# Four graph layers on one core: the last layer's merge fed with raw rows in place of finished edge states

### What does this kernel compute?

```python
dst = jnp.minimum((100000 * jax.random.uniform(key3, (50000,)) ** 2.0).astype(jnp.int32), 99999)
...
h = jnp.maximum(_layernorm(x), 0.0); x = x + _L0_gnn_ref(h, ...)
h = jnp.maximum(_layernorm(x), 0.0); x = x + _L1_gnn_ref(h, ...)
h = jnp.maximum(_layernorm(x), 0.0); x = x + _L2_gnn_ref(h, ...)
h = jnp.maximum(_layernorm(x), 0.0); x = x + _L3_gnn_ref(h, src, dst, W, bias)

def _L3_gnn_ref(feature, src, dst, W, bias):
    src_all, dst_all = concat(src, arange(n)), concat(dst, arange(n))
    inv_sqrt_deg = rsqrt(maximum(segment_sum(ones, dst_all, n), 1))[:, None]
    h = (feature * inv_sqrt_deg) @ W.T
    agg = segment_sum(h[src_all], dst_all, n)
    return relu(agg * inv_sqrt_deg + bias)
```

### Which lines change?

The scans, the projection and `state` leave the last layer. All chunks of gathered rows, own rows and state rows now lie side by side in one large tile, `terms`, kept for the whole layer; the state rows are stored to DRAM in the layer before it and read back, where ScalarE used to copy them within the core. A step multiplies the three raw parts (96 columns, as many as before) by a one-hot, and adds the result in PSUM at its node column's place in a window of 32 columns. The one-hots are now made on ScalarE (a Square of a difference for each step, a Relu for each 8 steps). VectorE finishes 8 columns at a time (sum, scale, bias, relu plus state, clear, put over the base row), after masking the state rows of 49 chunks. A block has 16 steps. Its chunk number, and the number of node columns that must have been finished, are read from the plan at run time: TensorE reads four lists for a block where it read one.

```diff
-STEP = 14
-COLS = 16
-WIDE = COLS - STEP + 1
-ACCS = 33
+STEP = 16
 HOTS = 2
+PARTS = 3
+UNIT = 8
+WINDOW = 32
...
-        k.bank = [ctx.enter_context(nc.psum_tensor(f"bank{n}", [P, 512], F32)) for n in range(8)]
+        k.banks = ctx.enter_context(nc.psum_tensor("banks", [P, 8 * 512], F32))
+        k.bank = [k.banks[:, n * 512:(n + 1) * 512] for n in range(8)]
...
+    order.settle(dve.tensor_copy(plan.unit[:], k.step_node[:]))
+    order.note(dve.tensor_scalar(plan.outs[:], plan.unit[:], WINDOW - 1, 7, ALU.bitwise_and, ALU.logical_shift_left))
+    order.settle(dve.tensor_scalar(plan.unit[:], plan.unit[:], UNIT.bit_length() - 1, None, ALU.arith_shift_right))
+    order.note(dve.tensor_scalar(plan.unit[:], plan.unit[:], 1.0, None, ALU.add))
...
+    order.settle(dve.tensor_scalar(plan.chunk[:, 1, :], plan.chunk[:, 0, :], 9, None, ALU.logical_shift_left))
+    order.note(dve.tensor_tensor(plan.rows[:, 0, :], plan.rows[:, 0, :], plan.chunk[:, 1, :], ALU.add))
+    order.note(dve.tensor_scalar(plan.chunk[:, 0, :], plan.chunk[:, 0, :], 1.0, None, ALU.add))
+
+    order.settle(dve.tensor_copy(plan.steps[:], plan.lasts[:]))
+    order.settle(dve.tensor_scalar(plan.steps[:], plan.steps[:], STEP.bit_length() - 1, None, ALU.arith_shift_right))
+    dve.tensor_scalar(plan.steps[:], plan.steps[:], 1.0, None, ALU.add).then_inc(k.planned.sem, 1)
...
-                        act.activation(flat(k.state[:, bass.ds(c.n, 1), :]),
-                                       x3[:, c.place, :, :].rearrange("p q f -> p (q f)"), ACT.Copy)
...
+                        if c.again:
+                            dve.wait_ge(*k.state_stored[c.place].at(c.uses))
...
+                    for c in turn.late(1):
+                        sp.wait_ge(*k.e_ln.centred.at(c.n + 1))
+                        sp.dma_start(edge_rows(k.state_rows, 0, c.n), x3[:, c.place, :, :].rearrange("p q f -> p (q f)")
+                                     ).then_inc(k.state_stored[c.place].sem, 16)
...
+        terms = sb("terms", [P, NC * WIDTH + SPAN])
...
         with nc.Block() as block:
             @block.gpsimd
             def _(pool):
...
+                def arrive(c):
+                    pool.wait_ge(*k.gathered[c % SLOTS].at(c // SLOTS + 1))
+                    pool.sem_inc(k.arrived.sem, 1)
+
+                for c in range(NC):
+                    for q in range(Q):
+                        pool.indirect_dma_start(out=term(c, 0)[:, q * F:(q + 1) * F], out_offset=None, in_=k.t3,
+                                                in_offset=bass.IndirectOffsetOnAxis(ap=k.table_index[:, c * Q + q:c * Q + q + 1], axis=0)
+                                                ).then_inc(k.gathered[c % SLOTS].sem, 16)
+                    if c:
+                        arrive(c - 1)
+                arrive(NC - 1)
 
             @block.scalar
             def _(act):
...
+                act.wait_ge(*k.lists_loaded.at(8))
+                act.wait_ge(*k.prepared.at(1))
+                act.activation(node_isd[:], node_isd[:], ACT.Sqrt, bias=one[:], scale=1.0).then_inc(k.node_rooted.sem, 1)
+                act.wait_ge(*k.turned_used.at(1))
+                parts = -(-k.STEPS // UNIT)
+                for part in range(parts + 1):
+                    if part < parts:
+                        if part >= 2:
+                            act.wait_ge(*k.hot_half.at(part - 1))
+                        for n in range(part * UNIT, min((part + 1) * UNIT, k.STEPS)):
+                            last = act.activation(squares[:, n % STEP, :], count[:], ACT.Square, bias=targets[:, n:n + 1], scale=-1.0)
+                        last.then_inc(k.squared.sem, 1)
+                    if part:
+                        first, b = (part - 1) * UNIT, (part - 1) * UNIT // STEP
+                        at = slice(first % STEP, first % STEP + min(UNIT, k.STEPS - first))
+                        if b >= HOTS:
+                            act.wait_ge(*k.merged.at(b - HOTS + 1))
+                        act.wait_ge(*k.squared.at(part))
+                        act.activation(hot[:, b % HOTS, at, :], squares[:, at, :], ACT.Relu, bias=one[:], scale=-1.0
+                                       ).then_inc(k.hot_half.sem, 1)
 
             @block.tensor
             def _(pe):
-                state = k.state_padded[:]
-                pe.wait_ge(*k.shifted.at(1))
+                pe.wait_ge(*k.lists_loaded.at(8))
                 for g in range(k.PLANS):
-                    last = pe.transpose(steps[g // 4][:, g % 4 * P:(g % 4 + 1) * P], k.step_ends[:, g, :], k.ident[:])
+                    last = pe.transpose(k.banks[:, g * P:(g + 1) * P], shifted[:, g * P:(g + 1) * P], k.ident[:])
                 last.then_inc(k.turned.sem, 1)
-                pe.wait_ge(*k.lists_loaded.at(4))
                 pe.wait_ge(*k.turned_used.at(1))
...
+                for bank in k.bank:
+                    pe.matmul(bank, zeros[:, 0:P], zeros[:], start=True, stop=True)
+                pe.sem_inc(k.drained.sem, WINDOW // UNIT)
+                for b in range(k.BLOCKS):
+                    steps = min(STEP, k.STEPS - b * STEP)
+                    moving = load_list(pe, f"row{b}", rows[b:b + 1, 0:steps], (NC - 1) * WIDTH + SPAN - F)
+                    out = load_list(pe, f"out{b}", outs[b:b + 1, 0:steps], (WINDOW - 1) * P)
+                    arrived = pe.value_load(chunk[b:b + 1, steps - 1:steps], min_val=1, max_val=NC)
+                    free = pe.value_load(unit[b:b + 1, steps - 1:steps], min_val=1, max_val=UNITS)
+                    pe.wait_ge(k.masked.sem, arrived)
+                    pe.wait_ge(k.arrived.sem, arrived)
+                    pe.wait_ge(k.drained.sem, free)
+                    pe.wait_ge(*k.hot_half.at(b * STEP // UNIT + -(-steps // UNIT)))
+                    for n in range(steps):
+                        data = terms[:, bass.ds(moving[n], WIDTH)].rearrange("p (t m) -> p t m", t=PARTS)[:, :, 0:F]
+                        last = pe.matmul(k.banks[:, bass.ds(out[n], PARTS * F)].rearrange("p (t f) -> p t f", t=PARTS),
+                                         hot[:, b % HOTS, n, :], data, start=False, stop=True,
+                                         skip_group_check=True)
+                    last.then_inc(k.merged.sem, 1)
 
             @block.vector
             def _(dve):
                 order = k.dve
...
                 order.enter(dve)
...
+                order.note(dve.memset(zeros[:], 0.0))
+                order.note(dve.memset(one[:], 1.0))
+                order.settle(dve.memset(terms[:, NC * WIDTH:], 0.0))
+                dve.sem_inc(k.prepared.sem, 1)
+                dve.wait_ge(*k.lists_loaded.at(8))
+                order.settle(dve.tensor_scalar(is_end[:], k.inv_sqrt_deg[:].rearrange("p c q -> p (c q)"), 0.0, None, ALU.is_gt))
                 dve.wait_ge(*k.turned.at(1))
                 for g in range(0, k.PLANS, 4):
                     width = min(4, k.PLANS - g) * P
-                    order.settle(dve.tensor_copy(targets[:, g * P:g * P + width], steps[g // 4][:, 0:width]))
+                    order.settle(dve.tensor_copy(targets[:, g * P:g * P + width], k.bank[g // 4][:, 0:width]))
                 dve.sem_inc(k.turned_used.sem, 1)
...
+                for c in range(NC):
+                    dve.wait_ge(*k.own_loaded[c % SLOTS].at(c // SLOTS + 1))
+                    at = term(c, 2).rearrange("p (q f) -> p q f", f=F)
+                    dve.tensor_tensor(at, at, spread(is_end[:, c * Q:(c + 1) * Q], Q, F), ALU.mult).then_inc(k.masked.sem, 1)
+                dve.wait_ge(*k.node_rooted.at(1))
+                order.settle(dve.reciprocal(node_isd[:], node_isd[:]))
+                for u in range(UNITS):
+                    place, c, half = u % (WINDOW // UNIT), u // 2, u % 2
+                    sums = k.banks[:, place * UNIT * P:(place + 1) * UNIT * P].rearrange("p (n w) -> p n w", w=P)
+                    nodes = slice(u * UNIT, (u + 1) * UNIT)
+                    now = t[:, u % RING, :, :]
+                    done = dve.value_load(node_steps[u:u + 1, UNIT - 1:UNIT], min_val=1, max_val=k.BLOCKS)
+                    dve.wait_ge(k.merged.sem, done)
+                    order.settle(dve.tensor_reduce(now, sums[:, :, 0:2 * F].rearrange("p n (t f) -> p n f t", t=2), AX, ALU.add))
+                    order.settle(dve.tensor_tensor(now, now, spread(node_isd[:, nodes], UNIT, F), ALU.mult))
+                    order.settle(dve.tensor_tensor(now, now, k.b3[:].unsqueeze(1).to_broadcast([P, UNIT, F]), ALU.add))
+                    order.settle(dve.scalar_tensor_tensor(now, now, 0.0, sums[:, :, 2 * F:3 * F], ALU.max, ALU.add))
+                    dve.memset(sums[:, :, 0:PARTS * F], 0.0).then_inc(k.drained.sem, 1)
+                    dve.wait_ge(*k.base_loaded[c % BASES].at(c // BASES + 1))
+                    dve.copy_predicated(base[:, c % BASES, half * UNIT:(half + 1) * UNIT, :], spread(k.has_edges[:, nodes], UNIT, F), now
```

(148 more changed lines are left out.)

122 lines of the change are left out of this document (18 added, 104 removed).

### Where does the old version spend its time?

How to read it: one execution, slowest core, us unless ns; L and a number is a source line. 1 busy time by engine, 2 the same in 40 slices (tenths; PEclk the granted TensorE clock), 3 DMA queues, 4 the chain that set the end, 5 groups by cost and what they waited for, 6 DMA issues and landing times. The chain is left out here.

```text
span 3713.1 us, 40186 instructions
## 1 busy us (share of the span) xinstructions
PE 2404.5 (65%) x11954; PEld 1833.7 (49%) x11954; DVE 2484.3 (67%) x5455; ACT 979.4 (26%) x2911; POOL 2541.8 (68%) x2563
## 2 busy tenths in 40 slices
PE   1893005666658888837669979956666555565687
PEld 0220003444437766726656656645555444454687
DVE  4997835777766666669964533378888644454799
ACT  0001212333323333212223333333333200000266
POOL 4777777777767777727877777777777677777200
PEclk9996555555557878765679989956655566666899
DMA  5102534444422222212234475433333211111133
GB/s 107 25 14 67 164 82 123 130 129 129 129 74 65 65 65 64 65 34 78 81 97 149 145 120 155 139 104 103 102 102 102 75 26 24 25 26 26 45 119 116
DMA packets 259349, 324.09 MB, mean 87 GB/s; under 512 B 61691, under 2 KB 145150, under 8 KB 259110
## 3 DMA queue, kind: packets, MB, share of 16 engines
q1 hardware_dynamic: 183548, 281.75, 24.6%
q0 software_dynamic: 75584, 39.74, 8.1%
HBM read 179.15 MB, written 142.52 MB: 87 GB/s over the span
## 5 line engine op out<-in xcount | busy, mean ns | idle before, releaser
L408 POOL DMA_INDIRECT dest_ring<-x,dst_index x392 | 406.7, 1038 | 155.5 <-issue 118.9
L408 POOL DMA_INDIRECT l_ring<-table,table_index x392 | 402.3, 1026 | 136.8 <-issue 119.2
L408 POOL DMA_INDIRECT l1a_ring<-table,table_index x392 | 389.7, 994 | 135.4 <-issue 119.2
L408 POOL DMA_INDIRECT l2b_ring<-table2b,table_index x392 | 385.4, 983 | 125.3 <-issue 119.3
L408 POOL DMA_INDIRECT l_ring<-table,src_index x392 | 380.4, 970 | 126.1 <-issue 119.2
L408 POOL DMA_INDIRECT l2a_ring<-table,table_index x392 | 373.1, 952 | 122.5 <-issue 117.7
L2319 PE MATMUL bank<-state,l_hot 128*128 x2352 | 319.0, 300 | 32.1 <-issue 31.9
L2319 PEld LDWEIGHTS bank<-state,l_hot 128*128 128x128 f32 x2352 | 309.5, 215 | 41.7 <-issue 41.5
L1173 PE MATMUL bank<-ident,l_n_rows 128*128 128x128 f32 x196 | 53.1, 426 | 260.2 <-ACT l_n_rows L1141 260.2
L2276 ACT ACTIVATE step_ends<-l_keep 128x512 bf16<-128x512 bf16 x84 | 51.1, 618 | 525.2 <-DVE l_acc L2347 514.6
L1173 PEld LDWEIGHTS bank<-ident,l_n_rows 128*128 128x128 f32 x196 | 43.6, 259 | 260.9 <-ACT l_n_rows L1141 260.9
(11 more groups left out here) (409 smaller groups left out, 6897.2 us busy)
## 6 DMA issues: line engine op xcount, KB each, us to landing
table<-dest_table SPq DMA_DIRECT2D x49, 264.0 KB, 3.3
l_n_h<-table SPq DMA_DIRECT2D x49, 264.0 KB, 3.1
dest_xin<-x SPq DMA_DIRECT2D x49, 256.0 KB, 2.9
l_n_x<-x SPq DMA_DIRECT2D x49, 256.0 KB, 4.2
nodes_after<-l_n_x SPq DMA_DIRECT2D x49, 256.0 KB
table<-l_n_out SPq DMA_DIRECT2D x49, 256.0 KB, 3.0
l1a_attr<-edge_attr SPq DMA_DIRECT2D x49, 256.0 KB
edge_gaps<-l1a_gap SPq DMA_DIRECT2D x49, 256.0 KB
```

What stands on the lines that cost most here:

```text
L408: pool.indirect_dma_start(out=ring[:, slot, q, :], out_offset=None, in_=table, in_offset=bass.IndirectOffsetOnAxis(ap=index[:, n * Q + q:n ...
```

### How fast was the old version?

| what | value |
|---|---|
| time, median of 3 (range) | 3722.41 us (3721.09 to 3725.8) |
| profiled execution: its own time | 3715.35 us |
| profiled execution: span | 3713.1 us |
| busy: PE, DVE, ACT, POOL | 2404.5, 2484.3, 979.4, 2541.8 us |
| mean granted TensorE clock | 0.715 of full speed |
| DMA | 324.09 MB, mean 87 GB/s |

### What did the forecast say?

The prediction took TensorE, with list reads and a mixed clock, to bound the last layer: start 2946 + layer 629 + last columns 8 = 3583, plus some 9 from span to median, 3592; it named 3590 us, between 3510 and 3670.

### What happened to the run time?

Faster: a run takes 3.7% less time than it did.

The changed kernel takes 3584.48 us (median of 4 executions, 3577.08 to 3593.12) beside 3724.11 us before: a ratio of 0.9625, 95% interval 0.9596 to 0.9654, about 140 us less. The profiled execution is the longest of the four: it took 3593.12 us, its span is 3591.3 us, its mean granted TensorE clock 0.701.

What follows compares the result with a forecast made beforehand.

Steps and rivals of the forecast that it cites:

- A tail of 223 us behind the last gather: Last layer: blocks 28 to 83, 56 at 3.98 us, run after all gathers; started at real chunks, about 130 us less tail.
- the last columns: End of the last layer: finishing the final node columns adds 8 us after the layer's 629 us.
- TensorE is the slowest: Last layer, per block of 16: matmuls 3.84 us, four register loads up to 2.4; r about 0.47 us with mixed clock.
- ScalarE is faster: Last layer's one-hots: Square about 0.23 us, Relu about 1.03, so 5.7 us a block, r = 0.36, less than TensorE.
- VectorE's finishing: Last layer: VectorE's finishing of node columns, estimated at 3.5 us per 8 columns, less again than ScalarE.
- The gathers and the layers before keep their time: Last layer's gathers: about 521 us for 392 tiles, from 2946 us; earlier layers, bound by their gathers, unchanged.
- The clock stays mixed: TensorE in the last layer: four loads between blocks give a mixture of clocks 0.50 and 1.00, r about 0.47.
- The counter-case: TensorE at half clock, two register-addressed operands per matmul: r = 0.63, layer 778 us, time 3741 us; chance of slower 0.05.
- The sum: Whole kernel: 2946 + 629 + 8 = 3583 us span, plus some 9 us makes 3592.
- The 9 us added from span to median time: Whole kernel: some 9 us added to the 3583 us span to reach the median time, 3592.

### Why the time came out as predicted, and what of the reasoning failed

The main cause of the gain is that the last layer's merge now starts each block at its real chunk, read from the plan, and so runs alongside the gathers: behind the last gather 91 us are left, where there were 246. With the waits alone put back to constant chunks the changed kernel took 3816.59 us, 232 us more than with the early start and 95 more than the kernel before. The rest of the change costs time: a block of 14 steps took 3.98 us, 0.28 us a step, and a block of 16 takes 7.03 us, 0.44 a step.

The prediction came step by step to 3592 us and named 3590; 3584 were measured. The path was right, but not the engine that sets its pace, and the closeness of the number is in part luck.

- *A tail of 223 us behind the last gather would shrink to the lag of the slowest engine.* Right, and the formula fits: the layer takes the largest value over e of G·e + r(1175 − 392e − 784e²), with e the share of the edges that have been gathered, G the time of all gathers and r the time of one of the 1,175 steps, of which 392e + 784e² can then be done. With the gathers' measured G of 538 us and the slowest engine's 0.44 us a step it gives 614 us (at e = 0.53); the layer lasted from 2961.6 to 3591.3, 630 us. Of the 16 that remain, 10 lie behind the last matmul, which ends at 3581.0, where 8 were predicted for the last columns; the other 6 are not assigned.
- *TensorE is the slowest, 0.47 us a step with a mixed clock and four list reads of up to 2.4 us a block.* Its size was nearly right, its rank was not. With every second Square left out (and so half of the rows left out of the sums) ScalarE was no longer full; the kernel took 3577.09 us, and TensorE 6.85 us a block, 0.43 a step. Blocks of 3.81 us at full clock and of 6.6 mostly at half took turns, with 2.5 to 2.8 us of gap behind a short block, but only 0.5 to 0.9 behind a long one. The reads are on the path, since doubling them made the kernel 61 us longer (3645.23 us). Of the 1.2 us more a block, 0.7 were longer matmuls at a lower clock (0.72, not 0.78) and 0.5 longer gaps: as predicted, the reads cost time and mix the clock. The small gaps suggest that behind a long block the reads run beside matmuls still queued, which the traces show only by the gaps.
- *ScalarE is faster, 0.36 us a step.* This is the step that failed. It needs 0.44, and from 3276 to 3565 us it is the one engine without a pause. A Square came every 0.29 us ((2.44 − 0.388) / 7), not 0.23, and a Relu took 1.13, not 1.03. The estimate scaled plain copies, and these instructions take their bias from a column in memory, which is the likely reason; no run changes the bias alone. The Trainium skill, "ScalarE: Activation LUTs", section "What ACT_TABLE_LOAD costs", gives 280 ns + 0.833 ns an element with such a bias, and about 93 ns of overlap back to back. The trace agrees: 388 ns for a Square of 128 and 1135 for a Relu of 1,024.
- *VectorE's finishing, put at 3.5 us per 8 columns, is less again.* Right, though the prediction names no row for it: the six instructions take 3.1 us in sum.
- *What the two near-equal limits mean.* ScalarE at 7.03 us a block hides TensorE at 6.85. Half of the Squares gave 7 us and half of the reads nothing (ratios 0.9608 and 0.963 beside 0.9625), neither beyond the noise; both together gave some 35 us (0.9532). So the prediction named the second slowest engine, and it was luck that this one is so close to the slowest. TensorE's 6.85 us is no fixed price either: with both edits its blocks took 6.04 us, mostly because the clock was 0.85 in place of 0.77.
- *The gathers and the layers before keep their time.* The gathers took 17 us longer beside the new work. The layer began 15 us later in the profiled execution; in the other kernels with the same earlier layers it began at 2947.7 to 2956.0 us, and before at 2946.3. How much of this is the change (the stored state rows) and how much scatter was not tried.
- *The clock stays mixed.* Right: 0.77 late in the layer, where the merge behind the gathers had 1.00 before. The counter-case, 0.63 us a step and 3741 us, did not come: TensorE is not at half clock throughout.
- *The sum.* Its errors cancel. In the formula 0.44 for 0.47 us a step takes 24 us off, and 538 for 521 us of gathers puts 9 back; the later start adds 15 and the longer end 8, so the span ends at 3591.3 us where 3583 were forecast. The 9 us added from span to median time came out the other way: the profiled execution was the longest of four, and the median lies 7 us below its span.

### What carries over to other kernels?

A merge that waits for the worst case of its input leaves its work behind the last arrival; waiting on the real index, read at run time, can pay even where it makes every step dearer (here 0.44 us for 0.28). What is left is then the largest lag over the whole run, so size every engine's time a step from rows of the same instruction with the same operands, and expect two limits to stand close: an experiment that relieves one alone may show nothing, and only both together show the second. Reads of lists into registers belong in TensorE's sum as time on its path, and so does what their gaps do to its clock: here, with the reads doubled, that was the larger part (0.7 of 1.2 us a block).

### What did the runs show of the hardware that was not expected?

GpSimd's issue of a gather, 0.94 us otherwise, often took 1.7 to 1.9 us while VectorE cleared PSUM and then overwrote base rows under a predicate. In the timeline of the kernel with every second Square left out:

```profile
3422.88 0.70 DVE L2365 MEMSET banks<- 128x768 f32 x1 [0.23 <-DVE l_t L2364]
3422.88 1.83 POOL L2275 DMA_INDIRECT l_terms<-table,table_index  x1 [0.30 <-issue]
...
3423.48 0.43 DVE L2367 COPY_PREDICATED l_base<-has_edges,l_t 128x256 f32<-128x256 uint8 x1
```

In the changed kernel 83 of the 392 gathers took over 1.05 us (51 of them 1.7 to 1.9), 49 us more in sum; 73 of them overlapped such a predicated copy, and only 5 of the 309 others did. With the merge's waits put back to constant chunks, so that most of it runs behind the gathers, the 392 issues took 500 us in place of 538. The Trainium skill, "SBUF — State Buffer", section "Who interferes with whom", says that VectorE and GpSimd share a port pair that some VectorE instructions hold for their whole length. The trace shows the longer issues and what ran beside them, but not that a port is the reason, and which of the two instructions holds GpSimd up was not tried. By the same count two inputs from SBUF alone don't do it: VectorE's addition of the bias row, with two such inputs as well, overlapped 76 of the 309 short issues and 6 of the 83 long ones.
